# A graph layer with split fp32 operands: one plain pair fewer of 32, other kinds in the last tile, and the residual summed earlier

**Profile.** The page is one execution under the profiler, slowest core; times in us unless marked ns, Lnnn a source line. Parts: engine busy times, 40 slices in busy tenths (PEclk is TensorE's granted clock), DMA queues, the critical chain, the costliest instruction groups (busy, mean ns, idle before and its releaser), DMA issues.

```text
span 807.2 us, 8482 instructions
## 1 busy us (share of the span) xinstructions
PE 772.2 (96%) x2880; PEld 539.3 (67%) x2880; DVE 721.6 (89%) x782; ACT 436.6 (54%) x496; POOL 729.9 (90%) x353
## 2 busy tenths in 40 slices
PE   2789999999999999999999999999999999999997
PEld 0456766676767767776776676766776767776675
DVE  4689999999899988989898999899998989899894
ACT  3447767665554554545554555555555465455553
POOL 2579899799998999989999999989989999999996
PEclk9699999999999999999999999999999999999999
DMA  9999999999999999999999999999999999999970
GB/s 270 346 362 363 351 364 364 331 363 364 368 374 375 377 376 373 374 370 373 367 372 374 375 373 373 368 370 369 368 373 371 373 368 374 364 366 374 371 266 13
DMA packets 151595, 285.77 MB, mean 354 GB/s; under 512 B 6144, under 2 KB 16384, under 8 KB 151552
## 3 DMA queue, kind: packets, MB, share of 16 engines
q1 hardware_dynamic: 75776, 142.62, 50.9%
q10 hardware_dynamic: 75776, 142.62, 50.8%
HBM read 281.02 MB, written 4.19 MB: 353 GB/s over the span
## 4 chain that ended last, share of the span: by engine, by line
DMA 39%; DVE 24%; PE 20%; issue 7%; POOL 5%; ACTq 3%; ACT 2%; DVEq 0%; POOLq 0%
DMA adj_sb<-in_adj_dram 35%; DVE raw_t L442 11%; DVE plain_t L442 5%; PE acc L508 5%; POOL a_lo L277 5%; PE acc L517 5%; PE acc L531 5%; PE acc L522 5%; DMA h_plain<-in_x_dram 3%; DVE a_lo L450 3%; ACT a_hi L329 2%; ACTq L180 2%; DVE turned L442 1%; DVE back L457 1%; DVE acc_sb L462 1%
## 5 line engine op out<-in xcount | busy, mean ns | idle before, releaser
L277 POOL TENSOR_TENSOR a_lo<-raw_t,a_hi 128x1024 fp32r<-128x1024 f32 x304 | 720.6, 2411 | 56.7 <-ACT a_hi L329 55.9
L329 ACT CAST a_hi<-raw_t 128x1024 fp32r<-128x1024 f32 x304 | 316.3, 1050 | 275.8 <-DVE raw_t L442 240.9
L442 DVE STREAM_TRANSPOSE raw_t<-adj_sb 128x1024 f32<-128x1024 f32 x304 | 362.1, 1216 | 5.3 <-PE acc L531 3.7
L517 PE MATMUL acc<-a_hi,h_hi 128*128 128x512 f32 x768 | 266.0, 428 | 11.2 <-ACT a_hi L329 11.0
L531 PE MATMUL acc<-a_lo,h_hi 128*128 128x512 f32 x768 | 264.7, 426 | 0.0
L508 PE MATMUL acc<-plain_t,h_plain 128*128 128x512 f32 x512 | 245.7, 603 | 11.9 <-DVE plain_t L442 11.9
L522 PE MATMUL acc<-a_hi,h_lo 128*128 128x512 f32 x768 | 240.9, 395 | 6.6 <-DVE h_lo L412 6.6
L442 DVE STREAM_TRANSPOSE plain_t<-adj_sb 128x1024 f32<-128x1024 f32 x128 | 156.6, 1223 | 46.1 <-DMA adj_sb<-in_adj_dram 45.9
L517 PEld LDWEIGHTS acc<-a_hi,h_hi 128*128 128x128 f32 x768 | 142.4, 189 | 74.6 <-ACT a_hi L329 27.5
L531 PEld LDWEIGHTS acc<-a_lo,h_hi 128*128 128x128 f32 x768 | 145.1, 189 | 58.2 <-issue 28.7
L522 PEld LDWEIGHTS acc<-a_hi,h_lo 128*128 128x128 f32 x768 | 144.6, 189 | 42.0 <-DVE h_lo L412 9.3
(11 more groups left out here) (22 smaller groups left out, 46.6 us busy)
## 6 DMA issues: line engine op xcount, KB each, us to landing
adj_sb<-in_adj_dram SPq DMA_DIRECT2D x126, 1024.0 KB, 16.6
adj_sb<-in_adj_dram ACTq DMA_DIRECT2D x126, 1024.0 KB, 20.5
x_res<-in_x_dram SPq DMA_DIRECT2D x16, 128.0 KB, 11.5
h_res<-in_L_gnn_h_dram SPq DMA_DIRECT2D x16, 128.0 KB, 11.8
x_res<-in_x_dram ACTq DMA_DIRECT2D x16, 128.0 KB, 10.8
h_res<-in_L_gnn_h_dram ACTq DMA_DIRECT2D x16, 128.0 KB, 13.0
out_dram<-acc_sb SPq DMA_DIRECT2D x16, 128.0 KB, 11.9
out_dram<-acc_sb ACTq DMA_DIRECT2D x16, 128.0 KB, 15.8
```

What stands on the lines that cost most here:

```text
L277: nc.gpsimd.tensor_tensor(a_lo[:, i % RAW_RING, :, :], raw_t[:, i % RAW_RING, :, :], a_hi[:, i % HIGH_RING, :, :].bitcast(fp32), ALU.subtr ...
L329: nc.scalar.copy(a_hi[:, i % HIGH_RING, :, :], raw).then_inc(a_hi_ready, 1)
L442: nc.vector.transpose(to.rearrange("p t (j r) -> p t j r", r=QUAD), blocks).then_inc(pair_turned, 1)
L517: nc.tensor.matmul(acc[:, u % ACC_RING, :], h_hi[:, k, i, :], a_hi[:, slot, i, :], start=(k == 0 and i == 0), stop=False)
```

**Timings so far.**

| | us |
|---|---|
| median of three runs | 810.53 (806.23 to 811.55) |
| the profiled execution, its own time | 809.0 |
| span of that execution | 807.2 |
| TensorE (PE) busy | 772.2, 96% |
| VectorE (DVE) busy | 721.6, 89% |
| GpSimd (POOL) busy | 729.9, 90% |
| ScalarE (ACT) busy | 436.6, 54% |
| DMA | 285.77 MB, 354 GB/s over the span |

**Task.**

```python
def reference(x, adj, L0_gnn_h):          # x, h: 8192 x 128; adj: 8192 x 8192, all float32
    h = jnp.maximum(_layernorm(x, axis=-1), 0.0)
    x = x + (1.0 - 0.1) * (adj @ h) + 0.1 * L0_gnn_h
    return x
```

**Change tried.** The kinds of a chunk's 32 pairs change in the first window: pair 5 goes from P to G, pair 6 from G to D (in the first ten windows of the order pair 6 stays G). In the last window of all, kinds of its own hold: two P, three G and three D in place of two, five and one. The sum x + 0.1 h is formed in `x_res` at the place of the former first addition, which now doesn't wait for the turning back; `write_out` waits for it, and adds 0.9 of the product. The small layernorm buffers now lie over the residual buffers, which makes room for one more low part of h.

```diff
-    KINDS = ("PGGDGPGG" "PGGDGPGG" "PGGDGPDG" "PGGDGPGG")
+    KINDS = ("PGGDGGDG" "PGGDGPGG" "PGGDGPDG" "PGGDGPGG")
...
+    LAST = len(WINDOW) - 1
...
-    KIND = [KINDS[k] for k in K_OF]
+    LAST_KINDS = "PDGGDPGD"
+    KIND = ["G" if v < 10 and k == 6 else KINDS[k] if v < LAST else LAST_KINDS[g] for (v, g), k in zip(ORDER, K_OF)]
...
+        acc_at = -(-nc.sbuf_base // 32) * 32
         acc_sb = sb("acc_sb", [P, CHUNK])
         x_res = sb("x_res", [P, CHUNK])
         h_res = sb("h_res", [P, CHUNK])
...
-        stats = sb("stats", [P, 2, 2, 6])
...
+        scratch_at = [acc_at]
+        def scratch(name, shape):
+            size = 4 * math.prod(shape[1:])
+            scratch_at[0] += size
+            return nc.alloc_sbuf_tensor_at(name, shape, fp32, offset=scratch_at[0] - size)
+        stats = scratch("stats", [P, 2, 2, 6])
...
-            def add_residual(u):
+            def sum_residual(u):
                 dve.wait_ge(res_loaded, 64 * (u + 1))
-                dve.wait_ge(turned_back, u + 1)
-                nc.vector.scalar_tensor_tensor(out=back[:, u % 2, :], in0=back[:, u % 2, :], scalar=1.0 - ALPHA,
-                                               in1=x_res[:, :], op0=ALU.mult, op1=ALU.add).then_inc(res_summed, 1)
+                nc.vector.scalar_tensor_tensor(out=x_res[:, :], in0=h_res[:, :], scalar=ALPHA, in1=x_res[:, :],
+                                               op0=ALU.mult, op1=ALU.add).then_inc(res_summed, 1)
             def write_out(u):
                 dve.wait_ge(res_summed, u + 1)
-                nc.vector.scalar_tensor_tensor(out=out_sb[:, :], in0=h_res[:, :], scalar=ALPHA, in1=back[:, u % 2, :],
-                                               op0=ALU.mult, op1=ALU.add).then_inc(out_ready, 1)
+                dve.wait_ge(turned_back, u + 1)
+                nc.vector.scalar_tensor_tensor(out=out_sb[:, :], in0=back[:, u % 2, :], scalar=1.0 - ALPHA,
+                                               in1=x_res[:, :], op0=ALU.mult, op1=ALU.add).then_inc(out_ready, 1)
```

More of the change, by code:

```diff
@@ L3 @@
 from contextlib import ExitStack
+import math
 def gnn_layer_kernel(nc: bass.Bass, x: bass.AP, adj: bass.AP, L0_gnn_h: bass.AP, out: bass.AP):
@@ L129, in gnn_layer_kernel @@
         first_root = sb("first_root", [P, 1])
-        stats = sb("stats", [P, 2, 2, 6])
[L131 to L138, removed]
+        scratch_at = [acc_at]
[4 more added lines that the diff above has]
+        stats = scratch("stats", [P, 2, 2, 6])
+        moments = scratch("moments", [P, 2, MOST, 2])
+        root = scratch("root", [P, 2, MOST])
+        recip = scratch("recip", [P, 2, MOST])
+        var_eps = scratch("var_eps", [P, MOST])
+        minus_mean = scratch("minus_mean", [P, MOST])
+        newton = scratch("newton", [P, MOST])
+        rstd = scratch("rstd", [P, 2, MOST])
+        shift = scratch("shift", [P, 2, MOST])
         acc = ps("acc", [P, ACC_RING, CHUNK])
@@ L491, in _ @@
                     if s == END[u] + SUM_AFTER:
-                        add_residual(u)
+                        sum_residual(u)
                     if s == END[u] + WRITE_AFTER:
```

**Predicted.** The prediction took TensorE and VectorE as almost balanced bounds, DMA close behind. Terms of -2.0 - 0.7, the start at +0 to +2 and a little more from DMA were put at about -3.5 us from 810.5: 807 us, 800 to 814.

**Effect.** Change in run time: +1.4%.

| | before | after |
|---|---|---|
| median, us | 811.04 (806.23 to 815.85, 4 runs) | 822.6 (817.43 to 829.52, 4 runs) |
| ratio | | 1.0139, 95% interval 1.0081 to 1.0197 |
| span of the profiled execution, us | 807.2 | 815.6 |
| VectorE busy, us | 721.6 | 747.6 |
| DMA over the span, GB/s | 354 | 350 |

The change made the kernel 1.4% slower. The profiled execution (817.43 us) is the fastest of the four, so its trace shows only a part of the loss: 8.4 us of span, where the medians lie 11.6 us apart.

A forecast was written before the change was run, and what follows sets the result against it.

The forecast's parts named there:

- One of the two additions behind the turning back leaves the path: 0.71 us less.: At the end of the kernel, one of two additions was to leave the path, for 0.71 us less.
- The smaller gain of the two counts: Steady part: with two engines almost balanced, only the smaller of their two gains was to shorten the time.
- half of TensorE's 4.0 us was counted: Steady part: 12 pairs turned split save TensorE 4.0 us; DMA must rise some 0.7%, so half was counted.
- The sum itself: Whole kernel: -2.0 - 0.7, start at +0 to +2, a little more if DMA follows: about -3.5 us from 810.5.
- VectorE gets 14 more low parts, 91% becomes 93 to 94%, which fits.: Steady part: 14 more low parts of 1.19 us, 17 us in all, were to fit in VectorE's idle time.
- GpSimd's four more low parts in the first windows, some 2 us.: First four windows: four more low parts on GpSimd at 2.3 us each, of which some 2 us may delay the start.
- The last window's new kinds: nothing.: Last window: two low parts leave GpSimd, but TensorE has no gap there to close, so nothing was counted.
- The strongest way to a slower time: DMA capped at 372 GB/s, windows freed late: 9 us lost at the start, some per chunk, 820 us; slower by over 1%: 0.12.

**Why the prediction was wrong.**

The main cause of the slowdown is the early sum x + 0.1 h. Put alone into the kernel before, it takes the median from 810.3 to 823.6 us (ratio 1.0197, interval 1.0116 to 1.0278), and each of these runs is above all of the kernel before; taken out of the changed kernel, with the new kinds left, it brings the ratio from 1.0139 down to 1.0047. In each of the two traces with the early sum one sum is very long, 5.63 and 7.06 us in place of 0.65, and ends 0.55 us after a run of GpSimd's low parts (its subtractions). The kernel before had one input of each addition in PSUM; the sum has both in SBUF. With one of them moved to PSUM, at the same place, all 16 took 0.65 to 0.73 us and the ratio was 1.0073.

The Trainium skill states this in "SBUF — State Buffer", section "Who interferes with whom": a VectorE instruction with two SBUF inputs contends with a GpSimd instruction that reads SBUF, and one with at most one SBUF input, outside the 2-port performance modes, does not. The runs agree: up to 7.06 us against at most 0.73.

- **"One of the two additions behind the turning back leaves the path: 0.71 us less."** That held: the chain ends with one addition of 0.69 us. But the prediction took the moved addition at its old duration and asked only where it stands, not what it reads. This is the step that failed: its term was 0 on VectorE, and the 16 sums took 18.7 us in the profiled run of the changed kernel, 8.3 us more than 16 x 0.65, of which 7 in two of them.
- **"The smaller gain of the two counts", and half of TensorE's 4.0 us was counted.** The thought was right, the size wrong: the gain is nil. With an estimated 29 us of TensorE's work left out (64 pairs at 0.46 us; its busy time in the trace fell from 772.2 to 756.2 us), the kernel before moved by a ratio of 0.9988 (0.996 to 1.0016). The row of TensorE at 99.97 of 100 us looked like the limit; VectorE's waits for landed windows, 41.2 us from 200 to 760 us, pointed at the one that counted.
- **The sum itself.** Its written terms, -2.0 - 0.7 with the start at +0 to +2, give -2.7 to -0.7 us; "about -3.5" needs a further gain from DMA for which no number stands. This is small beside the error.
- **"VectorE gets 14 more low parts, 91% becomes 93 to 94%, which fits."** That held: with the new kinds alone VectorE was busy for 93.9% from 200 to 400 us, and windows 25 to 60 took 417.9 us against 418.0 before.
- **"GpSimd's four more low parts in the first windows, some 2 us."** The size was too small: the start lost 5.5 us by window 10 (counted from 0) in the profiled run and 4.3 with the kinds alone, though the traces of the kernels with the old kinds differ by up to 2.4 us there. Giving the four low parts to VectorE instead gained nothing: the window came at 170.8 us, against 170.5. What is left is the pair that became split: VectorE's wait for a free raw tile grew from 0.3 us to between 6.4 and 9.0. That this wait is the cause is argued from the traces, not shown by a run.
- **"The last window's new kinds: nothing."** Near enough: from window 60 to the end the profiled executions take 46.6 us before, 45.6 after and 47.0 with the new kinds alone. In the changed kernel the last three windows are turned in 2.1 us more, and the tail behind them is 3.1 us shorter.
- **The strongest way to a slower time** had part of the shape, that DMA gives no more than its 372 GB/s (369 to 374 before, over stretches of 100 us) and that VectorE frees windows late. That its 820 us came near 822.6 is luck: it looked for the delay in the kinds, 9 us at the start and some in each chunk, and they cost only 0.3 to 0.5%, with nothing more from window 25 to window 60.

The loss stays because the windows' landing sets the pace: a window is loaded again only when VectorE has turned its pairs, and from window 25 to window 60 no run gains on the kernel before by more than 1.3 us. In the traces only the long holds stay: behind the 5.63 us sum the lateness rose from 5.3 to 9.3 us and behind the 7.06 us sum from 4.5 to 11.6, while seven sums of 1.10 to 2.10 us later in the same execution added 0.4 us. Why the medians lie further apart (11.6 us) than the two traces is open, as only one execution of each kernel has a trace.

**What to carry to other kernels.**

When an addition is moved, write down where its inputs lie and what GpSimd does at that time, not only what it waits for; here a second SBUF input on VectorE, beside a GpSimd at 95%, made an addition of 0.65 us last up to 7.06. A row "99.97 of 100 us busy" does not name the limit when another engine waits for DMA in the same stretch: leave out a few per cent of the busy engine's work and see whether the time follows. In this kernel, paced by DMA, one stall of 5 or 6 us stayed in the time for the most part, and stalls of up to 2 us left nothing that lasts.

**What the runs showed of the hardware.**

How long a VectorE addition with two inputs in SBUF took depended on the GpSimd work that it met. In the two traces with the early sum (the changed kernel, and the sum alone in the kernel before) 17 of 32 sums began while a low part of 2.4 us was in work on GpSimd. All 17 ended 0.55 to 0.57 us after the end of a low part. For 15 it was the first end, as for the sum at 402.84 us, which took 2.61 us. For two it was the third, after which GpSimd had run dry: the sum at 257.26 us in the changed kernel saw low parts end at 257.66, 259.99 and 262.35 us. The Trainium skill's "SBUF — State Buffer", section "Summary: rules for kernel authors", has the second one to issue blocked until the first finishes; the 15 agree, and for the two the wait went on through the next two. What decides between them is open.

The other side pays too. In the changed kernel 14 low parts took 2.79 to 2.90 us, and with the sum alone 15 took 2.78 to 2.91, each beside a sum; in the kernels without the early sum, or with one of its inputs in PSUM, none took over 2.49. In the kernel before, 11 of the 16 first additions, with one input in PSUM, began while a low part was in work, and none of them took over 0.70 us.

How many long holds an execution has was seen only in these two, one in each. That this makes the runs spread as they do (817 to 830 us after, 820 to 834 with the sum alone) was not shown.
